# Weight folds from the first mixing weights on, and a latent layer normalised behind its values

**Trace summary.** The page is one execution under the profiler, slowest core; times in us unless marked ns, Lnnn a source line. Parts: engine busy times, 40 slices in busy tenths (PEclk is TensorE's granted clock), DMA queues, the critical chain, the costliest instruction groups (busy, mean ns, idle before and its releaser), DMA issues.

```text
span 172.8 us, 3168 instructions; the slowest of 8 cores (170.0 to 172.8 us)
## 1 busy us (share of the span) xinstructions
PE 160.3 (93%) x1268; PEld 128.1 (74%) x1268; DVE 86.6 (50%) x237; ACT 58.2 (34%) x132; POOL 17.0 (10%) x45
## 2 busy tenths in 40 slices
PE   7899999899999999999697999898999997999983
PEld 5576888799999999887365679896576865466681
DVE  0799900351443235952899615724646650913651
ACT  2135233311011127243788732412054022052220
POOL 1283001500000000010000003003000202000010
PEclk9999999958999999999999999999999999999999
DMA  5899999999999998175000000000000000000000
GB/s 61 248 287 315 336 339 353 333 342 358 308 338 326 270 372 290 40 224 207 2 4 0 2 0 4 0 0 0 4 0 4 0 0 0 4 0 0 4 0 30
DMA packets 6813, 23.35 MB, mean 135 GB/s; under 512 B 1016, under 2 KB 2768, under 8 KB 6032
## 3 DMA queue, kind: packets, MB, share of 16 engines
q1 hardware_dynamic: 6800, 23.16, 41.8%
HBM read 23.03 MB, written 0.13 MB: 134 GB/s over the span
## 4 chain that ended last, share of the span: by engine, by line
PE 78%; DVE 8%; ACT 4%; DMA 3%; issue 3%; POOL 2%; SPq 1%; DVEq 0%; ACTq 0%; POOLq 0%
PE PS L1125 14%; PE PS L1138 6%; PE PS L1387 6%; PE PS L1065 6%; PE PS L1057 3%; PE PS L1285 3%; DMA less<-in_rope 3%; PE PS L1358 3%; PE PS L1013 2%; PE PS L1219 2%; PE PS L1235 2%; PE PS L1208 2%; PE PS L1186 2%; PE PS L1403 2%; PE PS L1412 2%
## 5 line engine op out<-in xcount | busy, mean ns | idle before, releaser
L1125 PEld LDWEIGHTS PS<-XT,WE 128*128 128x128 f32 x200 | 25.8, 209 | 0.3
L1125 PE MATMUL PS<-XT,WE 128*128 128x128 f32 x200 | 26.1, 293 | 0.0
L1065 PE MATMUL PS<-ones 128*128 128x128 f32 x130 | 22.6, 312 | 1.1 <-DVE absum L668 1.1
L1065 PEld LDWEIGHTS PS<-ones 128*128 128x128 f32 x130 | 19.2, 216 | 4.7 <-issue 3.5
L421 ACT ACTIVATE WE<-PS 128x512 f32<-128x512 f32 (+4 forms) x22 | 9.8, 449 | 25.6 <-PE PS L1369 11.2
L355 POOL TENSOR_TENSOR RS<-MV,eps 128x1 f32<-128x1 f32 x8 | 1.8, 228 | 127.7 <-DVE MV L634 127.7
L790 DVE TENSOR_REDUCE arena<-PS 128x4 f32<-128x1024 f32 x8 | 9.2, 1217 | 7.1 <-PE PS L1358 7.1
L752 DVE SCALAR_TENSOR_TENSOR gated<-early,PS 128x512 f32<-128x512 f32 (+2 forms) x7 | 4.4, 631 | 15.7 <-ACT early L487 11.8
L1138 PE MATMUL PS<-WE,early 128*128 128x256 f32 x50 | 12.0, 383 | 0.0
L487 ACT ACTIVATE early<-PS 128x512 f32<-128x512 f32 (+2 forms) x7 | 3.9, 553 | 21.7 <-PE PS L1125 21.7
L1387 PE MATMUL PS<-WE,arena 32*128 32x128 f32 x128 | 10.9, 296 | 0.0
(11 more groups left out here) (220 smaller groups left out, 254.7 us busy)
## 6 DMA issues: line engine op xcount, KB each, us to landing
WE<-in_experts SPq DMA_DIRECT2D x5, 1536.0 KB, 29.1
arena<-in_out SPq DMA_DIRECT2D x4, 640.0 KB, 20.6
arena<-in_mix SPq DMA_DIRECT2D x4, 576.0 KB, 10.1
arena<-in_wq SPq DMA_DIRECT2D x4, 512.0 KB, 13.1
arena<-in_w SPq DMA_DIRECT2D x1, 1408.0 KB, 26.7
WE<-in_experts SPq DMA_DIRECT2D x1, 1152.0 KB, 16.6
WE<-in_experts SPq DMA_DIRECT2D x1, 768.0 KB, 29.7
arena<-in_w3T SPq DMA_DIRECT2D x1, 640.0 KB, 28.4
```

What stands on the lines that cost most here:

```text
L1065: mm(PS[:, bank, 0:P], ones[:, :], ones[:, :], start=True, stop=True)
L1125: last = mm(PS[:, bank, f * P:(f + 1) * P], w[:, c, f * P:(f + 1) * P], XT[:, c, :], start=c == 0, stop=c == 1)
```

**Timings so far.**

| what | before |
|---|---|
| median of 3 runs (lowest, highest) | 174.34 us (173.53, 174.55) |
| the profiled execution: its own time, span of its slowest core | 174.9 us, 172.8 us |
| granted TensorE clock, mean by core | 0.98 to 1.00 |
| busy: PE, DVE, ACT, POOL | 160.3, 86.6, 58.2, 17.0 us |
| graph's masks ready on VectorE (end of L703) | 21.06 us |
| output fold of one item, eight instructions (L1023) | 1.04 us |
| 24 instructions of experts at 35.28 us; 32 later | 5.31 us; 3.57 us |
| causal keys (L1171) and values (L1176) | 1.92 us, 0.88 us |
| centring of the base weights (L1004) at 117.66 us | 1.74 us |
| DMA in slices of 4.3 us from the start, GB/s | 61, 248, 287, 315, 336, 339, 353, 333 |

**Computes.**

```python
# block 0: graph attention over the context, then 16 routed experts + a shared one
sim = einsum('bhnd,bhmd->bnm', Q, K) / (sqrt(d) * H)
sparse_mask = sim >= top_k(sim, 76)[0][:, :, -1:]
A = sigmoid(sim) * sparse_mask;  A = (A + swap(A)) * 0.5
# block 1, latent attention, 16 heads
q_hk  = (hidden_q @ Wq.T).reshape(b, s, H, K)
q_big = einsum('bshk,hkq->bshq', q_hk, w_kc_q)
kv_rope = kv_c * cos[None] + _rotate_half(kv_c) * sin[None]
q_r = einsum('bshq,hqr->bhsr', q_big, W_qr)
# keys: kv_rope through W_kr for each head; softmax over the keys;
# values: kv_rope, through w_kc_kv and Wo for each head
# block 1, feed-forward: ternary weights; block 2: shared attention, lora
# block 3: causal attention, its keys and values from the context by Wkv_expand
```

**Patch.** It has three parts. The folds: mixing weights are loaded first, item by item with the query weights, and rope, identity and key weights later; `x`, identity and gates are issued by ScalarE; a query fold gives rows of its product first, which ScalarE copies and TensorE transposes ("turned"); key folds fill two banks, one from each half of the rows. The latent layer: exponents stay unscaled and without sums, products with ones give the sums of each column beside the values, and VectorE divides the values. The order: output folds stand behind the experts, causal keys and values in the ternary and the shared layer; the transfers of the last two expert groups and of the third ternary weights come later. The table of PSUM banks follows.

```diff
@@ sync: order of the transfers
-            sp.dma_start(X[:, :], a["x"]).then_inc(first_loaded, 16)
-            sp.dma_start(gates[:, :], a["gates"]).then_inc(first_loaded, 16)
-            sp.dma_start(rope, a["rope"]).then_inc(rope_loaded, 16)
-            sp.dma_start(ident[:, :], a["ident"]).then_inc(ident_loaded, 16)
-            sp.dma_start(wkr1, a["wkr1"]).then_inc(keys_loaded, 16)
...
-            for n in range(4):
-                sp.dma_start(mix1[n], a["mix1"][n]).then_inc(mix_loaded[n], 16)
-                if n:
-                    query_weights(n - 1)
-            query_weights(3)
+            mixing_weights(0)
+            query_weights(0)
+            mixing_weights(1)
+            query_weights(1)
+            sp.dma_start(rope, a["rope"]).then_inc(rope_loaded, 16)
+            sp.dma_start(wkr1, a["wkr1"]).then_inc(keys_loaded, 16)
+            for n in (2, 3):
+                mixing_weights(n)
+                query_weights(n)
...
-            for g in range(NG - 1):
+            for g in range(NG - 2):
                 experts(g)
...
-            experts(NG - 1)
+            for g in (NG - 2, NG - 1):
+                experts(g)
+            for n in range(4):
+                sp.dma_start(out1[n], a["out1"][n]).then_inc(out_loaded[n], 16)
...
+            act.dma_start(X[:, :], a["x"]).then_inc(x_loaded, 16)
+            act.dma_start(ident[:, :], a["ident"]).then_inc(ident_loaded, 16)
+            act.dma_start(gates[:, :], a["gates"]).then_inc(gates_loaded, 16)
@@ scalar: exponents(n)
-                                              bias=NM[:, n, k:k + 1], scale=RS[:, :],
-                                              accum_out=DEN[:, n, k:k + 1])
+                                              bias=NM[:, n, k:k + 1], scale=RS[:, :])
@@ vector: the latent layer
-            def scale(n):
-
-                link(inverse("latent", n))
-                rows = PR[:, n, :].rearrange("p (k s) -> p k s", k=HG)
-                dve.tensor_tensor(rows, rows, DEN[:, n, :].unsqueeze(2).to_broadcast([P, HG, S]), ALU.mult) \
-                    .then_inc(probs_ready, 1)
+            def latent_values_out(n):
+                bank = wait_filled(dve, "latent", "v", n)
+                inverses = gated[:, (n % 2) * 2 * P:(n % 2 + 1) * 2 * P]
+                link(dve.reciprocal(inverses, PS[:, bank, 2 * P:4 * P]))
+                dve.tensor_tensor(OT[:, n % 2, :], PS[:, bank, 0:2 * P], inverses, ALU.mult) \
+                    .then_inc(drained[bank], 1)
@@ tensor: the folds
             def fold_keys(n):
 
-                bank = begin("fold", "keys", n)
-                for h in range(4):
-                    rows, at = DC * (h % 2), (h // 2) * S
-                    last = mm(PS[rows:rows + DC, bank, at:at + S], wkr1[rows:rows + DC, 2 * n + h // 2, :], kvT[rows:rows + DC, :],
-                              start=True, stop=True)
-                end(last, "fold", "keys", n)
+                banks = [begin("fold", "keys", 2 * n + r) for r in range(2)]
+                for q in range(2):
+                    for r in range(2):
+                        rows = slice(r * DC, (r + 1) * DC)
+                        last = mm(PS[:, banks[r], q * S:(q + 1) * S], wkr1[rows, 2 * n + q, :], kvT[rows, :],
+                                  start=True, stop=True)
+                        if q == 1:
+                            end(last, "fold", "keys", 2 * n + r)
...
                 for h in range(4):
-                    for c in range(2):
-                        last = mm(PS[:, bank, c * D + h * DC:c * D + (h + 1) * DC],
-                                  wq1[:, 4 * n + h, c * P:(c + 1) * P], CQ[:, 4 * n + h, :], start=True, stop=True)
+                    rows, i = slice(DC * (h % 2), DC * (h % 2 + 1)), h // 2
+                    last = mm(PS[rows, bank, i * D:(i + 1) * D], CQ[:, 4 * n + h, :], wq1[:, 4 * n + h, :],
+                              start=True, stop=True)
                 end(last, "fold", "query", n)
+
+            def fold_turned(n):
+
+                wait_drained(pe, "fold", "query", n)
+                bank = begin("fold", "turned", n)
+                for c in range(2):
+                    for i in range(2):
+                        at = (2 * c + i) * P
+                        last = pe.transpose(PS[:, bank, at:at + P], GT[:, i, c * P:(c + 1) * P], ident[:, :])
+                end(last, "fold", "turned", n)
...
+            def half_busy(count, bank):
+
+                for _ in range(count):
+                    mm(PS[:, bank, 0:P], ones[DC:, :], ones[DC:, :], start=True, stop=True)
...
                 end(mm(sim[i], qk0[:, 0, i * P:(i + 1) * P], qk0[:, 1, :], start=True, stop=True), "sim", i)
+                half_busy(2, 6)
+            fold_mixed(0)
             keep_busy(2, 6)
+            pe.wait_ge(ident_loaded, 16)
+            fold_mix(0)
+            keep_busy(2, 6)
+            fold_query(0)
+            keep_busy(1, 6)
+            fold_mixed(1)
+            fold_turned(0)
+            keep_busy(1, 6)
+            fold_mix(1)
+            keep_busy(2, 6)
+            fold_query(1)
+            keep_busy(1, 6)
+            fold_mixed(2)
+            fold_turned(1)
             pe.wait_ge(kv_ready, 1)
...
-            keep_busy(4, 6)
+            fold_mix(2)
+            keep_busy(2, 6)
+            fold_query(2)
+            keep_busy(1, 6)
+            fold_mixed(3)
+            fold_turned(2)
+            keep_busy(1, 6)
+            fold_mix(3)
             pe.wait_ge(keys_loaded, 16)
             wait_drained(pe, "kr", 0)
-            for n in range(4):
-                fold_keys(n)
-            keep_busy(2, 6)
-            fold_mixed(0)
-            for n in range(1, 4):
-                fold_mixed(n)
-                fold_mix(n - 1)
-                keep_busy(2, 6)
-                fold_query(n - 1)
-            fold_mix(3)
+            fold_keys(0)
...
             fold_query(3)
+            keep_busy(3, FREE)
+            fold_turned(3)
+            fold_keys(1)
+            keep_busy(2, FREE)
             turn("moe")
@@ tensor: behind the experts
             weight_means(1, 3)
 
-            pe.wait_ge(kv3_loaded, 32)
-            for k in range(2):
+            for n in range(ITEMS):
+                fold_out(n)
@@ tensor: latent_values(n)
-                for t in range(2):
-                    for e in range(2):
-                        at = n * 512 + e * 2 * P
-                        last = mm(PS[e * DC:(e + 1) * DC, bank, 0:2 * P], VV[:, t, :], PT[:, t, at:at + 2 * P],
-                                  start=t == 0, stop=t == 1, skip_group_check=True)
+                for sums in (1, 0):
+                    for t in range(2):
+                        for e in range(2):
+                            at = n * 512 + e * 2 * P
+                            last = mm(PS[e * DC:(e + 1) * DC, bank, sums * 2 * P:(sums + 1) * 2 * P],
+                                      ones[:, 0:DC] if sums else VV[:, t, :], PT[:, t, at:at + 2 * P],
+                                      start=t == 0, stop=t == 1, skip_group_check=True)
@@ tensor: the latent layer and behind it
             latent_queries(0)
             latent_queries(1)
-            wait_drained(pe, "latent", "q", 0)
             latent_scores(0)
-            fold_out(0)
             latent_scores(1)
-            fold_out(1)
+            latent_queries(2)
+            latent_queries(3)
+            latent_scores(2)
             latent_turned(0)
...
             centred("ra", ra_2)
-            keep_busy(3, 2)
+            causal_keys(0)
+            keep_busy(2, 3)
             turn("ternary")
-            keep_busy(3, 2)
+            causal_keys(1)
...
             centred("wb", wb_2)
+            causal_values()
```

More of the change, by code:

```diff
@@ L58, in latent_fills @@
     t = [[(4 + x, ("latent", f"t{x}", n)) for x in range(2)] for n in range(ITEMS)]
[L59 to L62, removed]
+    v = [[((6, 7)[n % 2], ("latent", "v", n))] for n in range(ITEMS)]
+    q = [[((6, 5)[n % 2], ("latent", "q", n))] for n in range(ITEMS)]
+    order = q[0] + q[1] + s[0] + s[1] + q[2] + q[3] + s[2] + t[0] + s[3] + t[1] + v[0] + t[2] + v[1]
+    return order + [(0, ("latent", "y", 0))] + t[3] + v[2] + v[3]
 def attention_fills(phase):
@@ L71, in all_fills @@
 def all_fills():
[L73 to L78, removed]
+    order = [(4, ("qk", 0)), (5, ("sim", 0)), (4, ("sim", 1))]
+    order += [(0, ("fold", "mixed", 0)), (2, ("fold", "mix", 0)), (3, ("fold", "query", 0))]
+    order += [(1, ("fold", "mixed", 1)), (7, ("fold", "turned", 0)), (2, ("fold", "mix", 1)), (3, ("fold", "query", 1))]
+    order += [(0, ("fold", "mixed", 2)), (7, ("fold", "turned", 1)), (1, ("kr", 0)), (2, ("fold", "mix", 2)),
+              (3, ("fold", "query", 2))]
+    order += [(1, ("fold", "mixed", 3)), (7, ("fold", "turned", 2)), (2, ("fold", "mix", 3))]
+    order += [(0, ("fold", "keys", 0)), (1, ("fold", "keys", 1)), (6, ("graph", 0)), (3, ("fold", "query", 3)),
```

(150 more changed lines are left out.)

53 lines of the change are left out of this document (25 added, 28 removed).

**After the run.** Change in run time: +0.69%.

The changed kernel took 176.09 us (median of 11 runs, 173.97 to 177.67), the kernel before in the same runs 174.43 us (173.53 to 174.73): a ratio of 1.0069, with a 95% interval of 1.0042 to 1.0097. It is slower by 0.7%; 169.0 us had been forecast. The ratio leaves disturbed executions out, in which the cores of one die run longer at a lower clock; the medians hold all runs.

The account below looks back on a forecast made before the run. TensorE was taken to bound the kernel almost throughout, by its queue and what it waits for. 174.3 - 5.3 (experts' turn) - 1.3 (to the latent output) + 1.3 (causal keys and values) = 169.0 us, between 166.0 and 172.5 us.

Parts of the forecast that it names:

- the experts' turn: Start of the experts' layer on TensorE: predicted at 28 us instead of 33.28 us, 5.3 us earlier.
- its worst case: Half clock in two more stretches, 2.6 us each, plus 3 us of stalls by sums and late third weights: 177 us.
- The first mixing product: Start of the query folds: first mixing weights, in the first 0.8 MB transferred, there near 7 us; before, it started at 16.81 us.
- item after item: Query folds before the experts: 4.4 us for each of four items with their fillers.
- the wide query products: Query fold of 1.97 us becomes four wide products, about 1.0 us, and four transposes, 0.5 us.
- the key folds: Before the experts' turn: in paired row halves they should halve from 4.27 us to about 2.1 us.
- From the experts' end to the latent output: Stretch from 72.13 to 104.82 us: 32.7 us estimated to become 31.4 us, 1.3 us less.
- 1.4 us more behind the experts: Behind the experts: four output folds, 4.2 us, stand where 2.8 us of causal keys and values stood.
- values with sums: Latent layer: four products of sums added for each item, 0.9 us each; the 1.24 us row scaling and its wait go.
- Causal keys and values later: Moved to the ternary and shared layers: values 0.9 us and second keys 0.4 us, 1.3 us back in all.
- the values: Causal values behind the base weights' centring, on the chain of waits: push the shared turn by 0.9 us.
- the keys: Second causal keys, placed later: cost 0.4 us over their fillers.

**Why the prediction was wrong.**

The forecast was 169.0 us, 5.3 us less; the kernel got 1.7 us slower (176.09 against 174.43 us). The main cause is a wait that the forecast did not price: TensorE stood idle behind the experts until the third ternary weights had landed and ScalarE had summed them, and did part of the work behind that wait at half clock. Together they cost about 3 us. The other large error is the experts' turn, which was to come 5.3 us earlier and came 1.8 us earlier.

**The wait behind the experts, in the forecast 0, measured about 3 us.** The forecast let the output folds start when the experts end, and named late third ternary weights only as a part of its worst case. The change puts 2.6 MB of output-fold weights ahead of the third ternary weights in the one transfer queue, while TensorE's queue still has the product that needs the sum of these weights ahead of the output folds. ScalarE's pass over them starts at 66.9 to 68.2 us, when they have landed, and takes 1.6 us. So TensorE can't pass about 68.5 to 69.8 us, however early the experts end: the cores that ended them at 65.7 us waited up to 3.75 us, and the folds behind the wait ran partly at 1.2 GHz, 5.3 to 6.5 us instead of 3.6 us on five of eight cores. From the experts' output to the latent layer's first transposes 7.40 us passed in the mean of one profile and 5.69 us in that of another, where 3.53 us pass without the wait. Loading the third ternary weights ahead of the output-fold weights, and nothing else, took the kernel from 1.0054 to 0.9886 of the kernel before on one chip (medians of 176.62 and 172.50 us), and only this stretch behind the experts got shorter. So without the wait the change is a gain of 1.1%.

The wait depends on how early the experts end. On another chip the kernel before took 176.92 us, and TensorE was granted less clock among the experts (0.84 to 0.94 on one core between 42 and 66 us). There the moved transfer gave 0.989 of the kernel before, and leaving the transfers but putting the output folds ahead of the waiting product gave 0.988. The changed kernel itself did not run there; with thirteen filler products (2.90 us) ahead of the waiting one it took 177.56 us, and its slowest core had no wait to fill, as its experts ended at 70.9 us and the sum was ready at 69.4 us. By these numbers it would have taken about 174.7 us without fillers, an estimate, as much as the two others. So the product's place is not shown to be worth anything by a run of its own, and the wait and the clock were not parted by one either: how they divide is seen only from core to core (a wait of 2.88 us and folds of 6.47 us beside 1.17 us and 3.60 us).

**The experts' turn, forecast 5.3 us earlier, measured 1.8 us.** The arithmetic of the folds held at full clock: item after item takes 4.2 to 4.7 us where 4.4 us had been summed, the wide query products take 1.08 us, the key folds 2.1 us, and from the last item's first product to the turn all cores need the same 7.6 us. Off were its two ends. The first mixing product was put at 7 us and began between 7.8 and 10.2 us, 8.7 us in the mean: six cores waited up to 2.2 us for the first mixing weights, and on the other two TensorE's own opening products lasted until then. And on six of eight cores the first eight of these products took 1.12 us instead of 0.66 us, which stretched the first item to between 5.2 and 6.7 us; the mean of all cores is 5.5 us, 1.1 us over the forecast. Core 0 of the changed kernel, the first products of the first and of the second item:

```profile
10.24 1.12 PE L1054 MATMUL PS<-arena 128*64 128x128 f32 x8 [2.22 <-DMA arena<-in_mix]
...
16.94 0.66 PE L1054 MATMUL PS<-arena 128*64 128x128 f32 x8
```

The clock column shows 1.00 for both. But core 0 of the kernel with the third weights first took the same time for the same eight products (1.11 us), behind 2.01 us without work, and there the column has it at 1.2 GHz, from 8.30 to 10.40 us (busy times and counts of PE, PEld, DVE, ACT and POOL, then granted clock, DMA share, GB/s):

```profile
8.30:10.40 2.10, 2.08 (x16) 1.43 (x16) 2.10 (x11) 0.30 (x2) 1.16 (x6) 0.52 0.95 321
```

So the slow first item is most likely half clock, too. The Trainium skill, "TensorE: Matmul & The Clock Gate", Part 1, has the slow level as the default one, which activity must end; that fits the durations of the first item, though the clock column of that profile does not show it.

And the 33.28 us taken for before are of its latest core; the mean is 32.65 us. Of the 5.6 us by which the two slowest cores differ at the experts' end (72.0 us before, 66.4 us after), 2.6 us are half clock in the experts' first products that the one had and the other had not.

While the wait stands, an earlier turn gains nothing: the core whose experts' turn came at 29.61 us waited 3.75 us, and the one whose turn came at 33.56 us waited 0.14 us. What was lost at the turn counts only once the wait is gone.

**From the experts' end to the latent output, forecast 1.3 us less, measured 1.0 us more, and 2.9 us less without the wait.** The means are 33.8 us before and 34.7 us after; with the third weights loaded first they are 30.9 us, 3.53 us up to the latent turn and 27.32 us from there, on every core, where 31.4 us had been forecast. That the means fall by 2.9 us and not by 1.3 us is for the most part clock: before, six of eight cores lost 1.6 us in this layer (31.6 against 30.0 us, with 0.79 of the clock granted from 82 to 90 us), and after, none. Beside a core at full clock before, the latent layer got 2.7 us shorter (30.0 to 27.3 us), which is what the forecast's terms add up to (1.3 us less in all, with 1.4 us more behind the experts). They agree in sum and not one by one: values with sums take 1.88 us for an item, but VectorE's last reciprocal of 128x256 sums takes 1.77 us, and with 0.43 us for the product behind it stands on the chain. The forecast has no term for these 2.2 us, so its hit here is in part luck.

**Causal keys and values later, forecast 1.3 us, measured 2.8 us.** The products cost 1.9 us in their late place: with them put back behind the experts, from the latent output to the first shared scores 16.7 us pass instead of 18.6 us. The forecast had 0.9 us for the values, which took 1.07 us on the chain, and too little for the keys. The other 0.9 us, in the forecast 0, are a wait that the table of banks brought: the latent output now fills bank 0, and so does the centring of the causal query weights behind it.

```profile
104.19 0.67 PE L1023 MATMUL PS<-early,less_mean 128*128 128x256 f32 x2 [0.67 <-DVE X L685]
```

TensorE waits with the centring until VectorE has added the latent output. Before, the output had bank 7, and the centring (L1004) started 0.2 us ahead of that addition (L660):

```profile
104.62 0.59 PE L1004 MATMUL PS<-early,less_mean 128*128 128x256 f32 x2
104.82 0.48 DVE L660 SCALAR_TENSOR_TENSOR X<-PS,TG,X 128x256 f32<-128x256 f32 x1 [3.15 <-PE PS L1219]
```

This is read from the trace; a kernel with the output in another bank did not run.

In sum, by the means of the first pair of profiles: 3.9 us of wait and half clock (2.2 us in the second profile), 3.5 us at the experts' turn and 1.5 us at the causal products stand on the wrong side, 1.6 us in the latent layer and 0.6 us among the experts on the right one, 6.7 us of the 7.1 us between forecast and measurement. These are distances between stages, not the worth of each by itself, as the wait takes up what an earlier turn gains.

**What to carry to other kernels.**

When work moves forward, follow every in-order queue, not only the engine's own: a transfer put ahead of another delays whatever waits for the other, and the gain before it ends in a wait at a fixed time. Ask of each instruction that waits what stands behind it: here moving one transfer turned 0.5% of loss into 1.1% of gain on one chip. Run a mended kernel beside the one that it mends, on the same chip: on a chip whose experts ended later, the same move met almost no wait. And read the gain from all cores: on a kernel timed by its slowest core, two profiles' slowest cores can differ by 2.6 us of clock that the change has nothing to do with.

**What the runs showed of the hardware.**

- Chips differ more than the change does. The kernel before took 174.3 to 174.4 us in the first and the last measurement and 176.92 us on the chip between. With the third weights first, core 0 was granted 0.86 of the clock there from 48 to 54 us and 0.84 from 60 to 66 us, among the experts, though TensorE was busy for the whole 6.00 us of both; on core 7, 32 products took 4.27 us instead of 3.57 us, with work on the chain without a gap since 36.8 us. No wait came before it, and what lowered the clock there stays open.
- A reciprocal of 128x256 values from PSUM took 1.76 us on VectorE, the product of 128x256 values from PSUM with as many from SBUF 0.42 us.
- VectorE's normalisation of 128x256 values took 0.41 us before and 1.52 us after, on all eight cores, with GpSimd's fills of 128x512 beside it:

```profile
28.59 0.53 POOL L402 MEMSET arena<- 128x512 f32 x1
28.68 1.52 DVE L667 TENSOR_SCALAR XN<-X,MV,RS 128x256 f32<-128x256 f32 x1 [1.02 <-POOL RS L362]
29.05 0.53 POOL L403 MEMSET arena<- 128x512 f32 x1
```

The Trainium skill, "SBUF — State Buffer", section "SBUF: two separate sides", tells of a port pair that GpSimd and some VectorE operations lock against each other for a whole instruction. The trace fits it, as the normalisation that starts 0.09 us behind the first fill ends at 30.20 us, 0.15 us behind the last of three, which began at 29.52 us; no run here took the fills away. It cost nothing here: TensorE had work without a gap until its turn at 30.29 us.
